# Cross attention: a third bank for the scores, the maxima turned in the bank of the output product

## What was changed

The scores get a third bank, taken in turn over all score steps, so that scores n wait for maxima n - 3. The maxima of the rows are turned in the bank of the output product, which therefore waits until the turned maxima were copied (`top_t`), while turning waits until the product before was added to x (`x`). The output product of sequence b - 1 moves from after score step 7 to between steps 6 and 7. VectorE's `residual` of sequence b - 1 moves from after maxima 1 of the next step to the end of the same step, behind `split(b + 2)` and ahead of `normalise(b, i, 0)`.

```diff
+SCORE_BANKS = 3
@@
-        ps_s, ps_p = ([m.ps(f"a_ps_{n}{i}") for i in range(2)] for n in "sp")
+        ps_s = [m.ps(f"a_ps_s{i}") for i in range(SCORE_BANKS)]
+        ps_p = [m.ps(f"a_ps_p{i}") for i in range(2)]
-        ps_m, ps_top = m.ps("a_ps_m", [P, TILES, C]), m.ps("a_ps_top")
-        top_bank = ps_top[:].bitcast(BF16)
+        ps_m = m.ps("a_ps_m", [P, TILES, C])
+        top_bank = ps_m[:].rearrange("p t c -> p (t c)").bitcast(BF16)
@@ VectorE, step(b, i)
                         if n == 1:
                             if within(b + 1, B):
                                 rows_of_maxima(b + 1)
-                            if within(b - 2, B):
-                                residual(b - 2)
                         if n == 3 and within(b - 1, B):
                             normalise(b - 1, 1 - i, 1)
                     if ahead:
                         split(b + 2)
+                    if within(b - 1, B):
+                        residual(b - 1)
                     normalise(b, i, 0)
@@ TensorE, scores(b, n)
-                    if n < 2:
-                        wait(pe, s["top"], b, SCORES, SCORES - 2 + n, back=1)
-                    else:
-                        wait(pe, s["top"], b, SCORES, n - 2)
+                    wait(pe, s["top"], b * SCORES + n, back=SCORE_BANKS)
@@ TensorE, output(b, i)
                     wait(pe, s["heads"], b, OCTETS, OCTETS - 1)
-                    wait(pe, s["x"], b, back=1)
+                    wait(pe, s["top_t"], min(b + 2, B - 1))
+                    if b == B - 1:
+                        wait(pe, s["x"], B - 2)
@@ TensorE, maxima_by_row(b)
                     wait(pe, s["top_split"], b, 4, 3)
                     wait(pe, s["top_t"], b, back=1)
+                    wait(pe, s["x"], b, back=3)
@@ TensorE, step(b, i)
                         if p == 5:
                             weigh(b, i, 0)
-                    if behind:
-                        output(b - 1, 1 - i)
+                        if p == 6 and behind:
+                            output(b - 1, 1 - i)
```

More of the change, by code:

```diff
@@ L1255, in maxima @@
                     dve.tensor_reduce(top[:, tile, quad * 4:quad * 4 + 4],
-                                      ps_s[n % 2][:, 0:4 * S2].rearrange("p (h s) -> p h s", h=4), AX.X, ALU.max,
+                                      ps_s[(b * SCORES + n) % SCORE_BANKS][:, 0:4 * S2].rearrange("p (h s) -> p h s", h=4), AX.X, ALU.max,
                                       negate=True).then_inc(s["top"], 1)
@@ L1318, in _ @@
                     step(b, b % 2)
-                residual(B - 2)
                 normalise(B - 1, (B - 1) % 2, 1)
@@ L1330, in scores @@
                         wait_loaded(pe, b)
-                    if n < 2:
-                        wait(pe, s["top"], b, SCORES, SCORES - 2 + n, back=1)
-                    else:
-                        wait(pe, s["top"], b, SCORES, n - 2)
+                    wait(pe, s["top"], b * SCORES + n, back=SCORE_BANKS)
                     for j in range(4):
                         h = 4 * quad + j
-                        last = pe.matmul(ps_s[n % 2][:, j * S2:(j + 1) * S2], q_pack[i][0:Q_ROWS, h, tile * P:(tile + 1) * P],
+                        last = pe.matmul(ps_s[(b * SCORES + n) % SCORE_BANKS][:, j * S2:(j + 1) * S2], q_pack[i][0:Q_ROWS, h, tile * P:(tile + 1) * P],
                                          k_pack[i][0:Q_ROWS, h, :], start=True, stop=True)
```

## What the kernel has to compute

```python
q = (tgt @ Wq.T).reshape(b, t, H, HD).transpose(0, 2, 1, 3)
k = (src @ Wk.T).reshape(b, s, H, HD).transpose(0, 2, 1, 3)
v = (src @ Wv.T).reshape(b, s, H, HD).transpose(0, 2, 1, 3)
scores = jnp.einsum('bhtd,bhsd->bhts', q, k) / np.sqrt(HD)
scores = jnp.where(mask, scores, -jnp.inf)
attn = jax.nn.softmax(scores, axis=-1)
out = jnp.einsum('bhts,bhsd->bhtd', attn, v)
return out.transpose(0, 2, 1, 3).reshape(b, t, d) @ Wo.T
x = x + _L0_xattn_ref(ctx_1024, _layernorm(x, axis=-1), ...)
```

## Baseline

| What | Before |
| --- | --- |
| Time, median of 3 runs | 975.72 us |
| The profiled execution, its time and its span | 976.13 us, 974.3 us |
| Attention, first and last scores' maxima start at | 619.3 and 777.5 us |
| Busy from 680 to 700 us: PE, DVE, ACT | 17.92, 16.36, 10.43 us of 20 |
| Granted TensorE clock from 640 to 800 us | 1.00 |
| Weight load of scores waiting for maxima, 640 to 760 us | 15.0 us, 22 times |
| Two output products start at | 692.75 and 703.33 us |
| Scores 4 start at 710.06 us, having waited for maxima 2 | 1.03 us |
| Scores 6 start, their maxima start | 702.45, 702.87 us |
| One maxima instruction (L1255), mean | 650 ns |

### One profiled run, no edit

How to read it: one execution, slowest core, us unless ns; L and a number is a source line. 1 busy time by engine, 2 the same in 40 slices (tenths; PEclk the granted TensorE clock), 3 DMA queues, 4 the chain that set the end, 5 groups by cost and what they waited for, 6 DMA issues and landing times. The chain is left out here.

```text
span 974.3 us, 14880 instructions
## 1 busy us (share of the span) xinstructions
PE 787.0 (81%) x5200; PEld 600.7 (62%) x5200; DVE 694.0 (71%) x1112; ACT 551.3 (57%) x867; POOL 128.5 (13%) x100
## 2 busy tenths in 40 slices
PE   4745999999739999999995673499988984985898
PEld 3634888888528778888884331266666642442897
DVE  1372899989686768676754872677888846995797
ACT  1445999986545555445543452155555553775994
POOL 1000000000022201222205950000000002330000
PEclk9976999999869999999997787599999996997899
DMA  9520000000020000000005399859999500000012
GB/s 249 171 72 31 0 1 1 1 1 1 0 97 2 1 0 0 0 0 0 0 1 145 99 139 167 139 52 109 118 118 107 46 2 6 1 0 1 22 65 87
DMA packets 79689, 49.89 MB, mean 51 GB/s; under 512 B 30379, under 2 KB 79019, under 8 KB 79275
## 3 DMA queue, kind: packets, MB, share of 16 engines
q1 hardware_dynamic: 79635, 49.19, 32.3%
HBM read 33.37 MB, written 15.40 MB: 50 GB/s over the span
## 5 line engine op out<-in xcount | busy, mean ns | idle before, releaser
L865 PE MATMUL c_ps_h<-c_xk,c_wk 128*128 128x512 f32 x384 | 97.7, 404 | 19.0 <-DVE c_xk L804 9.6
L1255 DVE TENSOR_REDUCE a_top<-a_ps_s 128x4 f32<-128x480 f32 x128 | 78.5, 651 | 28.4 <-PE a_ps_s L1337 27.0
L865 PEld LDWEIGHTS c_ps_h<-c_xk,c_wk 128*128 128x128 f32 x384 | 69.8, 191 | 44.6 <-DVE c_square L830 20.5
L1236 ACT ACTIVATE a_probs<-a_ps_p 120x512 f32<-120x512 f32 x128 | 70.1, 590 | 42.7 <-PE a_ps_p L1351 42.5
L873 PE MATMUL c_ps_o<-c_wv,c_squares 128*128 128x256 f32 x768 | 94.2, 284 | 0.0
L873 PEld LDWEIGHTS c_ps_o<-c_wv,c_squares 128*128 128x128 f32 x768 | 92.7, 192 | 0.1
L1337 PE MATMUL a_ps_s<-k_pack,q_pack 97*128 97x120 bf16 x512 | 52.7, 232 | 33.0 <-PEq L953 19.2
L1683 PE MATMUL o_ps<-w_out,o_hi 128*128 128x256 f32 x256 | 62.9, 287 | 16.3 <-DVE o_lo L1651 16.2
L757 ACT ACTIVATE c_square<-c_ps_h 128x512 f32<-128x512 f32 x64 | 38.3, 598 | 60.9 <-PE c_ps_h L865 58.1
L1337 PEld LDWEIGHTS a_ps_s<-k_pack,q_pack 97*128 97x128 bf16 x512 | 35.9, 104 | 55.7 <-issue 30.5
L1683 PE MATMUL o_ps<-w_out,o_lo 128*128 128x256 f32 x256 | 61.8, 283 | 0.0
(11 more groups left out here) (261 smaller groups left out, 1806.9 us busy)
## 6 DMA issues: line engine op xcount, KB each, us to landing
q_pack<-q_parts SPq DMA_DIRECT2D x96, 128.0 KB, 6.4
q_parts<-p_q_parts SPq DMA_DIRECT2D x24, 256.0 KB, 6.8
k_pack<-k_parts SPq DMA_DIRECT2D x96, 60.0 KB, 6.6
xs<-in_x SPq DMA_DIRECT2D x4, 1024.0 KB, 12.9
out<-xs SPq DMA_DIRECT2D x16, 256.0 KB, 2.2
k_parts<-s_k_parts SPq DMA_DIRECT2D x6, 480.0 KB, 7.3
s_ctx<-in_ctx SPq DMA_DIRECT2D x2, 960.0 KB, 9.9
context_values<-s_values SPq DMA_DIRECT2D x2, 960.0 KB, 6.2
```

The source lines that it names most:

```text
L865: last = pe.matmul(ps_h[h % 2][:], w_k[w_part][:, k, h * P:(h + 1) * P], k_parts[x_part][:, k, :], start=(n == 0 and k == 0), stop=(n == l ...
L1236: act.activation(probs[:, p, :], ps_p[p % 2][0:S2, :], ACT.Exp, scale=HD ** -0.5).then_inc(s["probs"], 1)
L1255: dve.tensor_reduce(top[:, tile, quad * 4:quad * 4 + 4], ps_s[n % 2][:, 0:4 * S2].rearrange("p (h s) -> p h s", h=4), AX.X, ALU.max, negat ...
```

## Forecast, written ahead of the run

The prediction took a loop through TensorE and VectorE to bound the attention: 11.4 us a step, 0.8 more, over twelve steps about 10 us, plus about 1 us in the first step without scores, giving 986.5 us, range 979 to 991.

## Measured

New time over old: 1.0177, so slower.

The changed kernel takes 994.39 us (median of 4 runs, 988.27 to 997.19), against 975.94 us before: ratio 1.0177, 95% interval 1.0117 to 1.0237. It is slower, by some 1.8%. Measured again on a second chip beside the last experiment it took 994.0 us, ratio 1.0198 (1.0139 to 1.0257).

What follows compares the result with a forecast made beforehand.

Steps and rivals of the forecast that it cites:

- neither engine bounds the attention alone: Attention step of 10.58 us: TensorE's own work some 9.2 us, the rest scores 4 and 5 waiting for VectorE's maxima.
- one loop through both sets the step: From scores 7 through VectorE's work and back to scores 7: 11.4 us a step, 0.8 more than before.
- the wait of scores 4 and 5 vanishes but comes back in the loop: Moved residual and third bank remove TensorE's wait, but the new chain adds 0.8 us in each of twelve steps.
- three banks don't bridge the residual: Scores ahead of the residual: three banks bridge two score steps, not the whole residual (2.75 us with copy).
- The rival of 961 us: Three banks hold TensorE's work over the residual; 1.2 us of waiting vanish in twelve steps; faster by over 0.2%: 0.14.
- the residual and the product come into one chain: Residual between split and next maxima 0, product before scores 7: 2.75 us (residual and copy) and 1.72 us join one chain.
- the end of the attention costs about 1 us more: First step without scores: turning the maxima waits for the residual's addition, about 1 us more.

Runs made afterwards that it cites:

- the last experiment: Changed kernel with only the output product put back behind score step 7, the copy of the turned maxima left late: 986.99 us, ratio 1.0133.

## Afterwards

### Why the prediction held in direction and missed in size

The main cause: the output product stands ahead of scores 7, and its 1.73 us on TensorE delay everything that follows from scores 7: maxima 7, the split, the addition to x, and behind them the maxima that TensorE waits for next. A step takes 11.36 us instead of 10.57. With the turned maxima copied early in both kernels, putting the product back behind scores 7 took the kernel from 985.5 to 973.2 us, the time of before, and the step from 11.36 to 10.13 us. The second cause is the late copy of the turned maxima, 8.5 to 8.9 us of waits for DMA and of half clock behind them, which the forecast did not have. The four combinations (the kernel before took 975.7 us beside the first and 974.5 us beside the second column):

| | Copy early | Copy late, as changed |
| --- | --- | --- |
| Product ahead of scores 7, as changed | 985.5 us | 994.0 us |
| Product behind scores 7 | 973.2 us | 987.0 us |

The two do not add up: with the copy late, the shorter loop of the product put back runs into longer waits for DMA (10.4 us from 640 to 800 us, against 9.1), and it gains 7.0 us instead of 12.3.

Point by point:

- **That neither engine bounds the attention alone, and that one loop through both sets the step.** Right. The loop was summed to 11.4 us from the rows of before; every step without waits for DMA took 11.36. TensorE's own work was put at 9.2 us a step, which is low beside the 17.92 us of 20 that it was busy before (9.5 us in a step of 10.58), but the sum does not use it.
- **That the wait of scores 4 and 5 vanishes but comes back in the loop.** Right. The old wait of 1.03 us for maxima 2 is gone; in its place stand about 1 us of waiting for the addition ahead of turning, and small ones at scores 3 to 5. The longer loop cost 12 x 0.79 = 9.5 us.
- **That three banks don't bridge the residual.** Right. With two banks for the scores and a bank of its own for the maxima the step took 11.93 us and the kernel 1004.7 us: the two bank changes together are worth 0.57 us a step, about one maxima instruction. The rival of 961 us, for which the step would have to be some 9.4 us, was not reached by any kernel; the shortest step was 10.13.
- **That the residual and the product come into one chain.** Right as a sum, but the two are not alike. With the product behind scores 7 the residual can stay at the end of the step, at 10.13 us. With the residual's statistics (2.0 us) taken out of the loop and the product left ahead, the step only fell to 11.16 us, since a second chain from scores 7 through the addition, turning, weighing and ScalarE's exponentials is nearly as long. No run put the whole residual back to its old place with the product ahead, so what that alone would give back is open.
- **That the end of the attention costs about 1 us more.** Mis-sized: it cost 3.7 us (26.63 against 22.94 us from the product of step 13 to the last). The wait of turning for the addition that the forecast named is there, 0.99 us. The rest is mostly the product again, which in the steps without scores delays the logits behind it and their exponential, so that weighing in the last step waits 0.69 us for ScalarE. With the product put back beside the early copy the stretch took 23.66 us.
- **What was missing: the transfers.** This is the step that failed: the forecast counted the copy of the turned maxima only as time of VectorE and put what the copy releases at nothing. The copy moved in time with the maxima ahead of it, and with it moved a queue: the three small transfers of maxima and, behind them, the loads of a later sequence. Before, the first was issued at 696.40 us for logits that ran at 705.27, 8.9 us later. In the changed kernel it was issued at 706.16 for logits that were ready at 713.00 (713.91 less the wait of 0.91), 6.8 us later, and landed late. With that copy placed inside the residual of the step before, and the loop as long as without this edit, the kernel took 985.5 us, without a wait for DMA. That is 8 to 9 us, as much again as the loop, and it carried the time past the forecast range of 979 to 991 us.

That this last kernel came within 1 us of the forecast of 986.5 us is in part luck: its end of the attention was 2.7 us dearer than forecast, and in its profile the first scores started at 614.8 us instead of 618.7, ahead of everything that the change touches.

The issue of the transfers before the change, and the logits that they are for:

```profile
696.40 1.85 SPq L1196 DMA_DIRECT2D q_pack<-a_top_t  x3
...
705.27 0.38 PE L1351 MATMUL a_ps_p<-q_pack,k_pack 100*120 100x256 bf16 x2
```

More than half of that second cost in the profile is not the wait but what followed it. In two steps TensorE waited 2.39 and 2.77 us for DMA, in two pieces each, its granted clock fell to half, and they took 15.18 and 15.56 us, 3.8 and 4.2 more than 11.36. In two others it waited 1.6 and 2.05 us, no fall followed, and they took 0.4 and 0.8 us more, since the wait for DMA took the place of the wait for the addition, about 1.2 us. With the same 1.2 us taken off, the waits of the two slow steps make 2.8 us and the half clock 5.2 of the 9.26 us, by this estimate. By the Trainium skill (TensorE: Matmul & The Clock Gate, Part 1: The HAM clock gate) the throttled clock is the default and activity releases it; the trace agrees as far as it goes: 0.50 to 0.52 from 676 to 682 us, where the second of two waits ran and behind it, and 1.00 again from 684 us, with TensorE at work since 676.79.

From 640 to 780 us the 8 KB transfers of maxima took a median of 5.7 us from issue to landing, hardly less than the 6.0 us of the 128 KB loads that share their queue:

```profile
q_pack<-q_parts SPq DMA_DIRECT2D x66, 128.0 KB, 6.0
...
q_pack<-a_top_t SPq DMA_DIRECT2D x35, 8.0 KB, 5.7
```

The Trainium skill (DMA: Bandwidth & Descriptors, Queues, rings and completion order) says that on each DMA engine descriptors are consumed in ring order; the trace agrees, in that a small transfer behind a load took as long as a load. The three issued at 643.85 us, over 19 us behind the last issue of the load before them, took a median of 1.9 us; those issued at 694.79, 4.5 us behind such an issue, took 2.7 us and were in time although their logits ran only 5.8 us later; those issued at 706.16, 2.1 us behind one, took 5.8. So it is not the lead alone that decides, but also what the queue still holds.

### What to carry to other kernels

When two engines feed each other in a loop, ask of a long instruction not only what it waits for but which small instruction stands behind it in program order and who waits for that one: ahead of scores 7 the product cost the loop all of its 1.72 us, behind them 0.49 us, since most of it ran beside VectorE's work. When an instruction moves, follow everything its semaphore releases, the DMA queue above all: a copy that came 2 us closer to its consumer turned into transfers that landed late, and the same instruction some lines earlier gave the time back.

### What was unexpected of the hardware

How long TensorE waited in a step did not tell whether its clock fell. In the second profile of the changed kernel a step with 1.95 us of waits for DMA in two pieces (0.90 and 1.05) lost its clock, 0.52 from 722 to 724 us, and took 13.71 us; a step with 2.02 us (0.90 and 1.12) kept 1.00 and took 12.16. In the changed kernel with its bank changes undone (two banks for the scores, one for the turned maxima) the clock fell with no wait for DMA at all, in steps with waits for VectorE of up to 1.31 us. Nine steps grew from 11.93 us to 13.4 to 13.6, some 14 us in all, though the first three with the same waits ran at full clock; with the turned maxima copied early, steps of 11.36 us ran at full clock throughout. What sets off the fall stays open.
